# Linear attention: the next batch is normalised in the middle of a step, and gate, output projection and residual stand behind the reading of keys

## The chip, the cores and the metric

The kernel runs on one core of a Trainium2 chip. A time is the device time of one execution in microseconds (us); of several runs the median counts. A profile is one execution taken by the hardware profiler; its span reaches from the first to the last instruction.

## What is computed

`x` is 16 batches of 256 tokens of width 128, in f32. Four layers follow one another, each added to `x`: a gated linear attention, a feed-forward block with its own attention and routed experts, a softmax attention with position bias, and the feed-forward block again. The change is in the first layer alone:

```python
q = short_conv(h @ Wq); k = short_conv(h @ Wk); v = short_conv(h @ Wv)   # h = layernorm(x)
q, k = rope(q, k)
s = clip((h @ Ws).reshape(B, T, H, M), -32, 32)
z = cumlogsumexp(s, axis=0); g = exp(z_prev - z); s_norm = exp(s - z)
# step1: hk = hk * g + k s_norm;  ok = q hk;  qv = softmax(ok)
# step2: hv = hv * g + s_norm v;  o  = qv hv
o = o * rsqrt(mean(o * o, -1) + EPS) * gnorm_w
o = o * silu(h @ Wg)
x = x + o.reshape(B, T, H * hv) @ Wo
```

The kernel does not scan: over the 256 tokens of a batch it writes both scans as masked matrix products with E = exp(s), divided by the running sums of E.

## The kernel before

`x` lies in SBUF for the whole program, 256 columns per batch (two blocks of 128 tokens). Each engine has its own instruction stream, written out by hand; semaphores join them. On an engine the order of the code is the order of execution.

The first layer is a software pipeline over the batches (`gla_steps`, L246). A step works at three batches at once: the tail of batch `a` (gate, output projection, residual), the second part of `b` (reading of keys, softmax, reading of values) and the first part of `c` (normalisation, projections, rotation, keys, running sums). There are 18 steps; in 14 of them all three are there, and 14 of the 18 are run by a loop of 7 rounds with two steps each.

What the steps are made of, by the lines that the rows name:

- VectorE: `gate(a)` (L351 to L358) multiplies the output of `a` by its norm and its gate. `layer_norm(c)`: statistics (L267, L271), then, once GpSimd has raised the variance to the power -1/2 (L407, L410), `g_xn` (L275). `residual(a)` (L363) adds the projected output to `x`; its source is the right half of PSUM bank 7. `read_keys(b)` (L281 to L285) scales the scores and takes off their maximum; `clip(c)` (L290) and `silu_gate(c)` (L305) follow ScalarE's tanh; `softmax(b)` (L295 to L301) ends with `g_pv`; `silu_qk(c)` (L310, L313); masks of values (L336) and of keys (L328); `sums(c)` is the long reciprocal (L332) of the running sums, the last instruction of a step.
- TensorE: `read_keys(b)` turns E (L470) and multiplies (L483, L486); `turn_gated(a)` L582; `turn_x(c)` L503, transposes of `g_xn`; `project_out(a)` L588; `turn_keys(b)` L495; `project(c)` L511 (state and gate) and L516 (q, k, v with the convolution as four taps each); `turn_p(b)` L470 again, from `g_pv` into the whole of bank 7, so behind the residual of the same step; `sums` L530 to L532; values, rotation, keys.
- ScalarE copies between PSUM and SBUF (L426 to L434) and does the exponentials and tanh. GpSimd does only the two powers of a step (L407 to L417).

In the order of before, a step of VectorE begins with `gate(a)`, `layer_norm(c)`, `residual(a)`, `read_keys(b)`, and TensorE's goes `read_keys(b)`, `turn_gated(a)`, `turn_x(c)`, `project_out(a)`, `turn_keys(b)`, `project(c)`, `turn_p(b)`.

Of the kernel before, what the change touches and what calls it, by code (L numbers as in the profile page):

```python
# [15 lines left out]
D = 128  # L16
# [50 lines left out]
def build(nc, io):  # L67
    with ExitStack() as ctx:
# [178 lines left out]
        def gla_steps(eng, step):  # L247

            step(None, None, 0, 1)
            step(None, 0, 1, 0)  # L250
            with eng.Fori(0, B // 2 - 1) as i:
                for k in range(2):
                    step(i * 2 + k, i * 2 + (k + 1), i * 2 + (k + 2), 1 - k)
            step(B - 2, B - 1, None, 1)
            step(B - 1, None, None, 0)

        def gla_vector(dve):
# [6 lines left out]
            def layer_norm(c):  # L264
                xt = [x[:, bass.ds(c * T + t * D, D)] for t in range(TB)]
                for t in range(TB):
                    nc.vector.bn_stats(g_st[:, 6 * t:6 * t + 6], xt[t]).then_inc(G["st"].sem, 1)  # L267
                dve.wait_ge(G["st"].sem, G["st"].at(c, TB))
                dve.sem_inc(passed, 1)
                for t in range(TB):  # L270
                    nc.vector.bn_aggr(g_mv[:, 2 * t:2 * t + 2], g_st[:, 6 * t:6 * t + 6]).then_inc(G["mv"].sem, 1)  # L271
                dve.wait_ge(G["rstd"].sem, G["rstd"].at(c, 1))
                dve.wait_ge(G["mv"].sem, G["mv"].at(c, TB))
                for t in range(TB):
                    nc.vector.tensor_scalar(g_xn[:, t * D:(t + 1) * D], xt[t], g_mv[:, 2 * t:2 * t + 1],  # L275
                                            g_rs[:, t:t + 1], ALU.subtract, ALU.mult).then_inc(G["xn"].sem, 1)
# [88 lines left out]
            def step(a, b, c, r):  # L365
# [3 lines left out]
                if first:  # L369
                    layer_norm(c)  # L370
                if tail:
                    residual(a)
                if second:
                    read_keys(b, r)
                if first:
                    clip(c)
                    silu_gate(c, q)
                if second:
                    softmax(b, r)
                if first:  # L380
                    silu_qk(c)
                if second:
                    for h in range(2):
                        mask_values(b, h)
# [17 lines left out]
        def gla_gpsimd(pool):  # L402
            def step(a, b, c, r):
                if c is not None:
                    pool.wait_ge(G["mv"].sem, G["mv"].at(c, TB))
                    pool.sem_inc(passed, 1)
                    nc.gpsimd.tensor_scalar(g_ve[:, :, None], v3(g_mv[:], TB, 1, 2), EPS, None, ALU.add).then_inc(G["ve"].sem, 1)  # L407
                    pool.wait_ge(G["ve"].sem, G["ve"].at(c, 1))
                    pool.sem_inc(passed, 1)
                    nc.gpsimd.tensor_tensor(g_rs[:], g_ve[:], neg_half[:, 0:TB], ALU.pow).then_inc(G["rstd"].sem, 1)  # L410
# [10 lines left out]
        def gla_scalar(act):  # L421
            def step(a, b, c, r):
                q, tail, second, first = 1 - r, a is not None, b is not None, c is not None
                if second:
# [3 lines left out]
                    nc.scalar.copy(g_sc[:], ps[4][:]).then_inc(G["okt"].sem, 1)  # L428
                if tail:
                    act.wait_ge(G["oT"].sem, G["oT"].at(a, 1))  # L430
                    nc.scalar.copy(g_oT[:], ps[7][:, 0:T]).then_inc(G["oTs"].sem, 1)
                if first:
                    act.wait_ge(G["xT"].sem, G["xT"].at(c, 1))
                    nc.scalar.copy(g_xnT[:, PAD:], ps[3][:, 0:T]).then_inc(G["xnT"].sem, 1)  # L434
# [26 lines left out]
        def gla_tensor(pe):  # L461
# [130 lines left out]
            def step(a, b, c, r):  # L592
                q, tail, second, first = 1 - r, a is not None, b is not None, c is not None
                if second:
                    read_keys(b, r)
                if tail:
                    turn_gated(a)
                if first:
                    turn_x(c)
                if tail:  # L600
                    project_out(a)
                if second:
                    turn_keys(b)
                if first:
                    project(c)
# [1353 lines left out]
```

## Time and profile before

| | |
|---|---|
| median of 3 runs | 1893.66 us (1888.53 to 1898.19) |
| profiled execution, its own time | 1885.99 us |
| its span | 1884.1 us |
| mean granted TensorE clock | 0.869 |
| TensorE matmul busy | 1478.3 us (78%) |
| VectorE busy | 1125.5 us (60%) |
| ScalarE busy | 727.8 us (39%) |
| GpSimd busy | 578.4 us (31%) |

Busy shares are means over the whole program; the layer that is changed takes about the first 503 us of the span, of which some 27 us pass until the inputs have landed. The granted clock is TensorE's share of full speed. In a timeline the idle time of an engine ahead of an instruction stands in brackets, with what ended it. A matmul in f32 shows as two records; a transpose as one.

### The profile page before, as it was taken

To read this page: it belongs to the slowest core of one execution; us is meant where nothing else is said; L and a number is where in the kernel's file an instruction comes from. 1 tells how busy PE (TensorE), PEld (TensorE's weight loads), DVE (VectorE), ACT (ScalarE), POOL (GpSimd) and SP (SyncE) were. 2 spreads that over 40 slices of the span, in tenths; PEclk is the share of its full clock that TensorE was granted. 3 is DMA by queue.
4 is the path that set the end of the run, shared out by engine and by line. 5 is a ranking of instruction groups with operands and counts; after the bars stand their busy time and mean duration, and the time that the engine had idled before them with its cause. 6 is when DMAs were issued, how large, how long until landed. Compare 5 with 4: busy or idle time off the path is not lost.

```text
span 1884.1 us, 40497 instructions
## 1 busy us (share of the span) xinstructions
PE 1478.3 (78%) x12180; PEld 908.5 (48%) x12181; DVE 1125.5 (60%) x3020; ACT 727.8 (39%) x1508; POOL 578.4 (31%) x1059
## 2 busy tenths in 40 slices
PE   3778778778347888887597599999998888888498
PEld 2556555556224444443376255555544444444276
DVE  2667676666457877773243356555667777874243
ACT  0212212211116655564242044444446655556143
POOL 1010010110224555543144223222323555542144
PEclk9889888889559989997698589999989988999599
DMA  6000000000043343330223433333334343430221
GB/s 199 1 1 0 0 0 0 0 0 0 20 93 82 88 95 82 91 73 19 69 77 101 101 70 78 79 77 79 85 78 90 81 92 87 95 86 16 62 81 55
DMA packets 125180, 116.80 MB, mean 62 GB/s; under 512 B 17255, under 2 KB 107885, under 8 KB 125028
## 3 DMA queue, kind: packets, MB, share of 16 engines
q1 hardware_dynamic: 119396, 102.28, 23.5%
q0 software_dynamic: 5632, 12.63, 1.9%
q8 instruction: 78, 1.28, 0.3%
q14 instruction: 74, 0.61, 0.1%
HBM read 61.06 MB, written 53.65 MB: 61 GB/s over the span
## 4 chain that ended last, share of the span: by engine, by line
PE 45%; DVE 11%; issue 7%; POOL 3%; SPq 3%; DMA 3%; ACT 1%; DVEq 0%; POOLq 0%; ACTq 0%
PE ps L1329 5%; PE ps L1635 4%; PE ps L1649 4%; PE ps L1333 3%; PE ps L1273 3%; PE ps L1278 3%; PE ps L1349 3%; DVE g_e L748 2%; PE ps L1246 2%; PE ps L1640 2%; DVE a_nm L748 2%; PE ps L1363 2%; PE ps L1285 2%; PE ps L1280 1%; PE ps L1247 1%
## 5 line engine op out<-in xcount | busy, mean ns | idle before, releaser
L1153 ACT ACTIVATE a_P<-ps 128x512 f32<-128x512 f32 (+1 forms) x384 | 215.4, 565 | 262.7 <-PE ps L1300 142.3
L748 DVE TENSOR_REDUCE a_nm<-ps 128x2 f32<-128x512 f32 x256 | 168.8, 683 | 74.7 <-PE ps L1285 71.1
L752 DVE TENSOR_REDUCE g_e<-ps 128x3 f32<-128x384 f32 x256 | 138.3, 555 | 122.1 <-PE ps L1288 120.4
L748 DVE TENSOR_REDUCE g_e<-ps 128x2 f32<-128x512 f32 x256 | 168.6, 682 | 52.3 <-PE ps L1285 51.1
L1278 PE MATMUL ps<-a_ks,a_qs 54*128 54x256 bf16 x384 | 108.3, 297 | 74.0 <-DVE a_nm L748 36.3
L954 POOL TENSOR_SCALAR a_ve<-a_mv 128x2 f32<-128x2 f32 x112 | 24.6, 219 | 382.8 <-DVE a_mv L693 377.0
L1278 PEld LDWEIGHTS ps<-a_ks,a_qs 54*128 54x128 bf16 x384 | 35.7, 95 | 155.6 <-DVE a_nm L748 65.3
L414 POOL TENSOR_SCALAR g_sv<-g_ss 128x8 f32<-128x8 f32 x16 | 3.2, 197 | 345.6 <-DVE g_ss L347 345.6
L1293 PE MATMUL ps<-a_qs,a_ks 57*128 57x256 bf16 x384 | 107.1, 290 | 2.5 <-ACT a_P L1153 1.2
L1285 PE MATMUL ps<-a_ks,a_qs 54*128 54x256 bf16 x384 | 107.7, 296 | 0.0
L1300 PE MATMUL ps<-a_qs,a_ks 57*128 57x256 bf16 x384 | 105.1, 284 | 0.0
L943 POOL DMA_INDIRECT row_sorted<-a_row,a_pr x64 | 65.6, 1024 | 126.7 <-DVE a_pr L678 117.0
L1153 ACT ACTIVATE g_rt<-ps 128x512 f32<-128x512 f32 (+1 forms) x96 | 53.9, 561 | 117.7 <-PE ps L1300 73.0
L1273 PE MATMUL ps<-later_k,identb 128*128 128x256 bf16 x256 | 76.5, 301 | 20.7 <-DMA a_ks<-qk_parts 8.7
L1635 PE MATMUL ps<-m_w,g_o 128*128 x160 | 88.3, 635 | 1.6 <-issue 0.7
L957 POOL TENSOR_TENSOR a_rs<-a_ve,neg_half 128x2 f32<-128x2 f32 x112 | 82.3, 735 | 20.7 <-POOL a_ve L954 20.7
L516 PE MATMUL ps<-g_xnT,g_wc 128*128 128x256 f32 x384 | 88.4, 387 | 0.0
L516 PEld LDWEIGHTS ps<-g_xnT,g_wc 128*128 128x128 f32 x384 | 75.8, 197 | 16.9 <-issue 4.5
L1681 ACT ACTIVATE g_o<-ps,a_colsf 128x128 f32<-128x128 f32 x80 | 36.6, 457 | 114.7 <-PE ps L1627 114.7
L1273 PE MATMUL ps<-later_q,identb 128*128 128x256 bf16 x256 | 73.3, 286 | 7.8 <-DMA a_qs<-a_mT 4.5
L1158 ACT COPY g_A<-ps 128x512 f32<-128x512 f32 x96 | 56.0, 583 | 47.3 <-PE ps L1333 47.2
L1712 DVE COPY g_ek<-ps 128x512 f32<-128x512 f32 x40 | 27.7, 692 | 76.2 <-PE ps L1640 74.2
(324 smaller groups left out, 4738.0 us busy)
## 6 DMA issues: line engine op xcount, KB each, us to landing
qk_parts<-a_pt SPq DMA_DIRECT2D x192, 96.0 KB, 2.3
qk_parts<-a_pt SPq DMA_DIRECT2D x288, 64.0 KB, 2.1
a_qs<-qk_parts SPq DMA_DIRECT2D x72, 192.0 KB, 3.6
a_ks<-qk_parts SPq DMA_DIRECT2D x72, 192.0 KB, 4.2
g_A<-row_sorted SPq DMA_DIRECT2D x40, 128.5 KB
g_B<-row_sorted SPq DMA_DIRECT2D x40, 128.5 KB
g_wc<-qk_parts SPq DMA_DIRECT2D x24, 192.0 KB, 3.9
g_cw<-qk_parts SPq DMA_DIRECT2D x24, 192.0 KB, 4.4
```

The lines of the kernel that those rows point to most:

```text
L516: ins = nc.tensor.matmul(out, g_wc[:, (n * KS + s) * P:(n * KS + s + 1) * P], g_xnT[:, s:s + T], start=(s == 0), stop=(s == KS - 1))
L748: nc.vector.tensor_reduce(a_nms[r % 2].rearrange("p (t h) -> p t h", t=TB)[:, :, slot(h)], ps[h % 2][:].rearrange("p (t c) -> p t c", t=TB ...
L752: nc.vector.tensor_reduce(a_m3s[r % 2][:, 3 * slot(h):3 * slot(h) + 3], ps[h % 2][:, 0:CAUSAL].rearrange("p (t c) -> p t c", c=P), AXX, AL ...
L957: nc.gpsimd.tensor_tensor(a_rs[li][:], a_ve[li][:], neg_half[:, 0:TB], ALU.pow).then_inc(S[f"rstd{li}"].sem, 1)
L1153: nc.scalar.activation(a_P[h % NP][:, 0:W], ps[2 + h % 2][:, 0:W], ACT.Exp).then_inc(S["PT"].sem, 1)
L1273: nc.tensor.matmul(out[:, P:CAUSAL], identb[:], later[:], start=True, stop=False)
L1278: nc.tensor.matmul(out[:, 0:T], q[:, 0:P], kk, start=True, stop=True)
L1285: nc.tensor.matmul(out[:, T:2 * T], q[:, P:T], kk, start=True, stop=True).then_inc(S["S"].sem, 1)
L1293: nc.tensor.matmul(out[:, 0:T], kk[:, 0:P], q, start=True, stop=True)
L1300: nc.tensor.matmul(out[:, T:2 * T], kk[:, P:T], q, start=True, stop=True).then_inc(S["ST"].sem, 1)
L1329: nc.tensor.matmul(bank[col:col + VA, c:c + T], va[:, 0, h, :], a_P[h % NP][:, 0:T], start=True, stop=not ffn)
L1635: nc.tensor.matmul(ps[r][:], m_zT[r], m_w1[:, bass.ds(e * HID, HID)], start=True, stop=True).then_inc(M["h"].sem, 1)
```

## The change

A step is given a fourth batch, `d`, the one after `c`. Statistics and normalisation now work at `d`, one step ahead: the statistics behind `silu_gate(c)`, the normalisation behind `silu_qk(c)`. On VectorE `read_keys(b)` follows `gate(a)` at once and `residual(a)` moves behind `softmax(b)`. On TensorE `turn_x(c)` and `turn_keys(b)` go ahead of `turn_gated(a)`, and `project_out(a)` goes behind `project(c)`. ScalarE copies the turned `x` ahead of the turned output. A step that only normalises batch 0 is put ahead of the others, and the loop has 6 rounds in place of 7, with more steps written out on either side.

```diff
         def gla_steps(eng, step):
-            step(None, None, 0, 1)
-            step(None, 0, 1, 0)
-            with eng.Fori(0, B // 2 - 1) as i:
+            step(None, None, None, 0, 0)
+            step(None, None, 0, 1, 1)
+            step(None, 0, 1, 2, 0)
+            with eng.Fori(0, B // 2 - 2) as i:
                 for k in range(2):
-                    step(i * 2 + k, i * 2 + (k + 1), i * 2 + (k + 2), 1 - k)
-            step(B - 2, B - 1, None, 1)
-            step(B - 1, None, None, 0)
+                    step(i * 2 + k, i * 2 + (k + 1), i * 2 + (k + 2), i * 2 + (k + 3), 1 - k)
+            step(B - 4, B - 3, B - 2, B - 1, 1)
+            step(B - 3, B - 2, B - 1, None, 0)
+            step(B - 2, B - 1, None, None, 1)
+            step(B - 1, None, None, None, 0)
...
         def gla_vector(dve):
-            def layer_norm(c):
+            def statistics(c):
...
+            def normalise(c):
+                xt = [x[:, bass.ds(c * T + t * D, D)] for t in range(TB)]
                 dve.wait_ge(G["rstd"].sem, G["rstd"].at(c, 1))
...
                 if tail:
                     gate(a, q)
-                if first:
-                    layer_norm(c)
-                if tail:
-                    residual(a)
                 if second:
                     read_keys(b, r)
                 if first:
                     clip(c)
                     silu_gate(c, q)
+                if d is not None:
+                    statistics(d)
                 if second:
                     softmax(b, r)
+                if tail:
+                    residual(a)
                 if first:
                     silu_qk(c)
+                if d is not None:
+                    normalise(d)
...
         def gla_gpsimd(pool):
-                if c is not None:
-                    pool.wait_ge(G["mv"].sem, G["mv"].at(c, TB))
+                if d is not None:
+                    pool.wait_ge(G["mv"].sem, G["mv"].at(d, TB))
...
         def gla_scalar(act):
                     nc.scalar.copy(g_sc[:], ps[4][:]).then_inc(G["okt"].sem, 1)
+                if first:
+                    act.wait_ge(G["xT"].sem, G["xT"].at(c, 1))
+                    nc.scalar.copy(g_xnT[:, PAD:], ps[3][:, 0:T]).then_inc(G["xnT"].sem, 1)
                 if tail:
                     act.wait_ge(G["oT"].sem, G["oT"].at(a, 1))
                     nc.scalar.copy(g_oT[:], ps[7][:, 0:T]).then_inc(G["oTs"].sem, 1)
-                if first:
-                    act.wait_ge(G["xT"].sem, G["xT"].at(c, 1))
-                    nc.scalar.copy(g_xnT[:, PAD:], ps[3][:, 0:T]).then_inc(G["xnT"].sem, 1)
...
         def gla_tensor(pe):
                 if second:
                     read_keys(b, r)
+                if first:
+                    turn_x(c)
+                if second:
+                    turn_keys(b)
                 if tail:
                     turn_gated(a)
                 if first:
-                    turn_x(c)
+                    project(c)
                 if tail:
                     project_out(a)
-                if second:
-                    turn_keys(b)
-                if first:
-                    project(c)
                 if second:
                     turn_p(b)
```

What that makes of TensorE's stream, in the second step of the loop, from the end of `read_keys(b)` to `turn_p(b)`. Before (line, operation, tiles, shape; `ISA` and `REGISTER_ALU` rows belong to waits):

```order
L486 MATMUL ps<-g_A,g_E 64x128 x2
L582 MATMUL ps<-ident,g_o 128x128 x2
L500 ISA
L503 MATMUL ps<-ident,g_xn 128x128 x2
L588 MATMUL ps<-g_wo,g_oT 128x128 x2
L495 MATMUL ps<-ident,g_sc 128x128 x4
L507 REGISTER_ALU
L508 ISA
L511 MATMUL ps<-g_wsg,g_xnT 128x384 x2
L516 MATMUL ps<-g_xnT,g_wc 128x256 x12
L470 MATMUL ps<-ident,g_pv 128x128 x4
```

The same place of the changed kernel, whose lines have moved by 8 (L590 is the turn of the gated output, L596 the output projection, L519 and L524 the projections):

```order
L494 MATMUL ps<-g_A,g_E 64x128 x2
L508 ISA
L511 MATMUL ps<-ident,g_xn 128x128 x2
L503 MATMUL ps<-ident,g_sc 128x128 x4
L590 MATMUL ps<-ident,g_o 128x128 x2
L515 REGISTER_ALU
L516 ISA
L519 MATMUL ps<-g_wsg,g_xnT 128x384 x2
L524 MATMUL ps<-g_xnT,g_wc 128x256 x12
L596 MATMUL ps<-g_wo,g_oT 128x128 x2
L478 MATMUL ps<-ident,g_pv 128x128 x4
```

The turns of `x` and of the keys have come ahead of the turn of the gated output, and the output projection has gone from ahead of the projections to behind them, next to the turn of p.

VectorE's stream in the same step, behind the gate. Before:

```order
L271 BN_AGGR g_mv<-g_st 128x2 x2
L272 REGISTER_ALU
L275 TENSOR_SCALAR g_xn<-x,g_mv,g_rs 128x128 x2
L363 ISA
L363 TENSOR_TENSOR x<-x,ps 128x256
L281 TENSOR_TENSOR g_ok<-ps,g_rz 128x512
L283 TENSOR_REDUCE g_mx<-g_ok 128x8
L285 TENSOR_TENSOR g_ok<-g_ok,g_mx 128x512
L290 TENSOR_SCALAR g_sc<-ps 128x256 x2
```

In the changed kernel L281 (normalisation), L369 (residual) and L274 (statistics) stand further back, around the softmax (L301 to L307) and the product with the cosines (L319):

```order
L274 BN_AGGR g_mv<-g_st 128x2 x2
L301 TENSOR_REDUCE g_sm<-g_ek 128x8
L303 RECIPROCAL g_sm<-g_sm 128x8
L305 TENSOR_TENSOR g_ek<-g_ek,g_sm 128x512
L307 TENSOR_TENSOR g_pv<-g_ek,g_rz 128x512
L369 ISA
L369 TENSOR_TENSOR x<-x,ps 128x256
L316 SCALAR_TENSOR_TENSOR g_qkv<-g_e,ps 128x512
L318 REGISTER_ALU
L319 TENSOR_TENSOR g_qk<-g_qkv,cos 128x512
L278 REGISTER_ALU
L281 TENSOR_SCALAR g_xn<-x,g_mv,g_rs 128x128 x2
```

The statistics now run ahead of the softmax, the residual directly behind it, and the normalisation last of these, for the batch of the step to come.

## Rows read from the trace of the kernel before

**Rows 1.** Waits of TensorE, 77.5 to 447.4 us: waiting and awaited instruction, us in total, times, longest us

```profile
PE ps L582 <- DVE g_o L358: 37.3, 14, 3.0
PE ps L503 <- DVE g_xn L275: 28.7, 13, 2.3
```

**Rows 2.** Busy time by stretch: stretch, length, each engine's busy time, granted clock, DMA

```profile
77.50:447.40 369.90, 285.05 (x1613) 207.55 (x1614) 255.39 (x496) 72.72 (x169) 35.93 (x52) 0.88 0.00 0
...
450.50:455.00 4.50, 4.50 (x15) 3.27 (x14) 2.49 (x4) 0.70 (x2) 0.00 (x0) 0.50 0.00 0
...
237.00:244.00 7.00, 6.19 (x49) 4.19 (x48) 5.96 (x13) 0.98 (x3) 0.04 (x1) 1.00 0.00 0
244.50:247.40 2.90, 2.62 (x16) 1.45 (x14) 2.90 (x1) 0.24 (x1) 1.48 (x1) 0.50 0.00 0
...
486.90:503.00 16.10, 7.76 (x40) 5.04 (x40) 5.39 (x13) 0.74 (x2) 1.83 (x2) 0.50 0.00 1
```

**Rows 3.** Timeline of TensorE: start, length, line, count, [idle before, releaser]

```profile
447.33 0.44 PE L582 MATMUL ps<-ident,g_o 128*128 128x128 f32 x2 [3.04 <-DVE g_o L358]
450.07 0.69 PE L503 MATMUL ps<-ident,g_xn 128*128 128x128 f32 x2 [2.31 <-DVE g_xn L275]
450.55 1.06 PE L588 MATMUL ps<-g_wo,g_oT 128*128 128x128 f32 x4
...
452.26 2.76 PE L511 MATMUL ps<-g_wsg,g_xnT 128*128 128x384 f32 x4
454.82 5.81 PE L516 MATMUL ps<-g_xnT,g_wc 128*128 128x256 f32 x24
460.46 0.60 PE L470 MATMUL ps<-ident,g_pv 128*128 128x128 f32 x4
461.70 0.67 PE L530 MATMUL ps<-a_ks,tri 128*128 128x256 f32 x2 [0.65 <-ACT a_ks L448]
...
485.00 1.12 PE L470 MATMUL ps<-ident,g_pv 128*128 128x128 f32 x4 [5.30 <-DVE g_pv L301]
```

**Rows 4.** Timeline of VectorE over the same step and the start of the next

```profile
442.63 3.35 DVE L332 RECIPROCAL g_rz<-ps 128x512 f32<-128x512 f32 x1
...
447.19 0.48 DVE L267 BATCH_NORM_STATS2 g_st<-x 128x6 f32 x2
447.82 0.25 DVE L271 BATCH_NORM_AGGREGATE g_mv<-g_st 128x2 f32<-128x6 f32 x2 [0.15 <-DVE g_st L267]
449.41 0.60 DVE L275 TENSOR_SCALAR g_xn<-x,g_mv,g_rs 128x128 f32 x2 [1.34 <-POOL g_rs L410]
451.75 0.42 DVE L363 TENSOR_TENSOR x<-x,ps 128x256 f32 x1 [1.74 <-PE ps L588]
452.50 0.69 DVE L281 TENSOR_TENSOR g_ok<-ps,g_rz 128x512 f32<-128x512 f32 x1 [0.32 <-PE ps L495]
...
456.73 0.68 DVE L295 TENSOR_REDUCE g_sm<-g_ek 128x8 f32<-128x512 f32 x1
...
458.41 0.69 DVE L301 TENSOR_TENSOR g_pv<-g_ek,g_rz 128x512 f32<-128x512 f32 x1
...
464.12 1.02 DVE L336 TENSOR_TENSOR g_B<-ps,tri 128x384 f32<-128x384 f32 x2 [1.63 <-PE ps L464]
...
471.87 3.35 DVE L332 RECIPROCAL a_ks<-ps 128x512 f32<-128x512 f32 x1
```

**Rows 5.** Timeline of TensorE at the start of the stage

```profile
61.35 0.60 PE L470 MATMUL ps<-ident,g_pv 128*128 128x128 f32 x4
...
77.47 0.69 PE L582 MATMUL ps<-ident,g_o 128*128 128x128 f32 x2 [3.04 <-DVE g_o L358]
...
84.33 5.35 PE L516 MATMUL ps<-g_xnT,g_wc 128*128 128x256 f32 x24
89.51 0.60 PE L470 MATMUL ps<-ident,g_pv 128*128 128x128 f32 x4
```

**Rows 6.** Timeline of VectorE at the start of the stage

```profile
46.23 3.35 DVE L332 RECIPROCAL g_rz<-ps 128x512 f32<-128x512 f32 x1
```

More of the change, by code:

```diff
@@ L363, in residual, with step @@
                 nc.vector.tensor_tensor(xb, xb, ps[7][:, T:2 * T], ALU.add).then_inc(G["x"].sem, 1)
-            def step(a, b, c, r):
+            def step(a, b, c, d, r):
                 q, tail, second, first = 1 - r, a is not None, b is not None, c is not None
@@ L402, in gla_gpsimd, with step @@
         def gla_gpsimd(pool):
-            def step(a, b, c, r):
-                if c is not None:
-                    pool.wait_ge(G["mv"].sem, G["mv"].at(c, TB))
+            def step(a, b, c, d, r):
+                if d is not None:
+                    pool.wait_ge(G["mv"].sem, G["mv"].at(d, TB))
                     pool.sem_inc(passed, 1)
                     nc.gpsimd.tensor_scalar(g_ve[:, :, None], v3(g_mv[:], TB, 1, 2), EPS, None, ALU.add).then_inc(G["ve"].sem, 1)
-                    pool.wait_ge(G["ve"].sem, G["ve"].at(c, 1))
+                    pool.wait_ge(G["ve"].sem, G["ve"].at(d, 1))
                     pool.sem_inc(passed, 1)
@@ L421, in gla_scalar, with step @@
         def gla_scalar(act):
-            def step(a, b, c, r):
+            def step(a, b, c, d, r):
                 q, tail, second, first = 1 - r, a is not None, b is not None, c is not None
@@ L590, in project_out, with step @@
                 ins.then_inc(G["y"].sem, 1)
-            def step(a, b, c, r):
+            def step(a, b, c, d, r):
                 q, tail, second, first = 1 - r, a is not None, b is not None, c is not None
```

## The prediction

> **What bounds the kernel now.** I read the stage of the linear attention only, since no later line changes. First the waits of TensorE over 13 equal steps: it stands 37.3 us in front of the turn of the gated output (L582, for the gate L358) and 28.7 us in front of the turn of the next batch (L503, for the normalised rows L275) [rows 1]. Nothing else there costs it as much. From L582 of the first full step (77.47) to that of the last (447.33) are 13 steps [rows 3, 5], so a step takes (447.33 - 77.47) / 13 = 28.45 us.
>
> Then the timelines of one step, to see which chain ends last. VectorE's long reciprocal starts at 442.63; I call that 0. Gate and reciprocal together last to 4.56 (L267 starts at 447.19) [rows 4]. TensorE turns the gated output at 4.70, waits again, turns the normalised batch at 7.44, projects out at 7.92, turns the keys, and begins the projections L511 at 9.63, L516 at 12.19; at 17.83 it turns p (L470) [rows 3]. The next reciprocal starts at 471.87, 29.24 after the first [rows 4]. So the statistics, GpSimd's power and the normalisation stand in full on the path to the projections: this is what the edit goes at.
>
> Last the granted clock by stretch: over these 13 steps it is 0.88 of full, and it is 0.50 in 450.5 to 455, right where the projections begin [rows 2]. With only two levels, 0.50 (1.2 GHz) and 1.00 (2.4 GHz), 0.88 means low for (1 - 0.88) / 0.5 = 24% of 28.45 us, some 6.8 us of each step.
>
> **The change part by part.** No instruction of the steady step is added or dropped; three engines and GpSimd get another order, which I follow from the reciprocal's start.
>
> *Gate and its turn.* Unchanged: gate done at 4.56, L582 at 4.70 [rows 3, 4]. The turn of x now stands ahead of it, and of the keys too, in a time in which TensorE only waited (3.04 us in front of L582 [rows 3]); six transposes fit there. VectorE goes from the gate straight to the reading of keys.
>
> *Projections.* What is queued behind the gate's wait on TensorE is now L511 itself. Two transposes at low clock take 0.48 (450.07 to 450.55 [rows 3]); at full clock at least half, 0.24; I take 0.4, so L511 starts at 5.10. L511 took 2.56 at clock 0.50 (452.26 to 454.82 [rows 2, 3]), so 1.28 at full clock; L516 took 5.18 where nothing slowed it (84.33 to 89.51 [rows 5]). They end at 11.56.
>
> *Output projection and residual.* L588 to the residual's start took 1.20 at low clock (450.55 to 451.75 [rows 3, 4]), a bound above; half is the bound below; 0.75 taken, since the handing over does not shrink with the clock. Residual possible at 12.31 by TensorE. By VectorE: 4.56 + 4.23 from reading the keys to the row sums (452.50 to 456.73, with the waits for ScalarE inside) + 0.88 for the statistics now standing there (447.19 to 448.07) + 2.37 of softmax (456.73 to 459.10) = 12.04 [rows 4]. So TensorE is later, by 0.27 us. Residual 0.42 [rows 4], and the turn of p, which overwrites the bank the residual reads, starts at 4.56 + 0.54 + 6.46 + 0.75 + 0.42 + 0.07 of handing over = 12.80 instead of 17.83. This is the one new wait of TensorE: behind it stand sums, reading of values and rotation.
>
> *Rest of the step.* From L470 to the next reciprocal were 11.41 us (460.46 to 471.87), of which 0.65 was a wait for ScalarE's exponential (L530) [rows 3, 4]. The exponential follows the projection of values, which is now over about 1.2 us before the turn of p, so I drop the 0.65: 10.76. GpSimd's power has the softmax as cover. The normalisation, 0.60, goes in front of the value masks, where VectorE had 1.63 of idle time [rows 4]; without that cover it would cost its 0.60. GpSimd's queue has the same order as before.
>
> At full clock a step is thus 12.80 + 10.76 = 23.56, and 4.89 less than 28.45.
>
> *The two odd steps.* Batch 1 has no tail: 61.35 - 46.23 = 15.12 from reciprocal to turn of p [rows 5, 6]. Reciprocal, reading, statistics and softmax need 3.3 + 4.23 + 0.88 + 2.37 = 10.8; with some 1.3 for copies and the cold projections I put 12.1, a gain of 3.0. The last step with a tail and keys has no projection: 485.00 - 471.87 = 13.13 [rows 3, 4]; now 4.56 + 2.85 (reading without clip and gate) + 2.37 + 0.42 = 10.2, a gain of 2.9. Together 5.9.
>
> *The clock.* The trace of before cannot show the clock of the new order, and it decides a third of the gain. Bound above: always full, nothing lost. Bound below: low for 6.8 us as now, all of it over the projections, 3.4 us lost. Between the end of the matmuls that read the keys (447.33 - 3.04 = 444.29, so 1.66) and the projections remain 3.4 us of transposes and idle time, where there were 8.0 (1.66 to 9.63) [rows 3]. I take the middle, one low piece of 3.4 us per step, 1.7 lost.
>
> The row that speaks for a low piece at all: in 237 to 244 TensorE was busy 6.19 of 7.00 us at full clock, with thin matmuls and transposes, and in 244.5 to 247.4 the clock was 0.50 [rows 2]. The Trainium skill ("TensorE: Matmul & The Clock Gate", section "Why this matters for your kernels") has drops come from long idle gaps between bursts of matmuls. By that rule the new step, whose longest gap is shorter than the old, would stay at full clock, and the time would be that of the first rival. The trace disagrees at 244.5, where the engine had hardly been idle, so I give that rule's outcome a small chance.
>
> **Sum.** 14 full steps: 14 x (4.89 - 1.7) = 44.7, and 5.9: 50.6 us. The profiled execution took 1885.99 with a span of 1884.1; the median of the three runs is 1893.66, 0.4% above it. From the median: **1843 us** (1835 as a profiled run).
>
> **The rivals.**
> *Full clock throughout.* For it: shorter waits. Against: the row at 244.5. Gain 14 x 4.89 + 5.9 = 74.4: 1819.
> *As much low clock as now.* For it: the gap before the projections stays, with two waits beside it. Against: it is less than half as long. Gain 14 x (4.89 - 3.4) + 5.9 = 26.8: 1867.
> *The change doesn't do what it says.* VectorE's reciprocal and gate could be all that counts, the early normalisation hidden anyway. Against: L503 waits 2.31 behind a turn that has already taken place [rows 3]. It would give 1890 to 1894.
> *Slower.* The clock never comes back within a step, as in 486.9 to 503, where it is 0.50 for 16 us while VectorE and TensorE wait for each other [rows 2]. The projections would take 12.9 instead of 6.46, the rest of the step some 5 more (half of its 10.76): 23.56 + 11.5 = 35 us a step, 6.6 more than now, 14 x 6.6 - 5.9 = 87: 1980. It decides from 9.8 us of low clock on the path of each step, 2 x 4.89; now there are 6.8. Against it: dense projections have brought the clock back in each step so far (0.50 before 455, 5.18 for L516 in rows 5).
>
> **How the numbers follow.** Forecast 0.60 (own range 1831 to 1855, from 0.9 to 2.5 us lost to the clock, roughly), full clock 0.15, as low as now 0.17, no change 0.04, slower 0.04. A measurement of this kernel tells about 0.5% (9 us) from no change. Faster is the sum of the first three, 0.92; same 0.04; slower 0.04. The range reaches from the full-clock case to the case as low as now, 1820 to 1865.
>
> **What would show it.** A step of about 25.3 us between two turns of the gated output; L511 within half a microsecond of L582; no wait left in front of the turn of x; a new wait of TensorE of about 0.6 us in front of L470's turn, for the residual; the residual 12 to 14 us behind the reciprocal's start; no wait at the sums; a granted clock of about 0.93 over the steps. Wrong would make it: the turn of p waiting more than 2 us for the residual, a wait of the normalisation for GpSimd, or a clock below 0.85.

## The result, and the profile after

| | before | after |
|---|---|---|
| time, us, median of four runs each on one chip | 1891.1 (1887.01 to 1898.19) | 1814.01 (1810.72 to 1815.84) |
| ratio, with its 95% interval | | 0.9608 (0.9575 to 0.9641) |
| profiled execution, time and span | 1885.99, 1884.1 | 1812.66, 1810.7 |
| mean of the 14 full steps | 28.51 | 23.88 |

A full step is one in which all its batches are there. The kernel is faster, as forecast, but by more: 1814 lies under the forecast of 1843 and under the range's lower end of 1820. The profiled executions differ by 73.4 us in span. The first transpose of the next stage begins at 436.56 us instead of 508.89, so 72.3 us of it come from the stage that was changed, and 1.1 from the rest, where nothing changed.

Waits of TensorE over the full steps (waiting and awaited instruction, us in total, times, longest), which answer to [rows 1]:

```profile
PE ps L590 <- DVE g_o L364: 12.4, 12, 1.7
PE ps L478 <- DVE x L369: 9.8, 14, 0.7
```

The wait for the gate has fallen from 37.3 to 12.4 us, that for the normalised batch (28.7 us) is gone from the list, and a new one has come: the turn of p waits 0.7 us in each step for the residual.

Busy time by stretch, with the granted clock third from the end, which answers to [rows 2]:

```profile
68.60:402.90 334.30, 294.84 (x1736) 211.42 (x1736) 270.06 (x528) 79.74 (x183) 37.77 (x54) 0.93 0.00 0
73.50:76.80 3.30, 3.30 (x8) 1.97 (x7) 1.70 (x3) 1.21 (x4) 0.00 (x0) 0.50 0.02 5
94.00:97.30 3.30, 3.15 (x19) 1.76 (x16) 3.27 (x3) 0.76 (x2) 1.46 (x1) 0.50 0.00 0
```

Over the 14 full steps the clock was 0.93 of full, against 0.88. In time that is (1 - 0.93) / 0.5 x 334.3 / 14 = 3.3 us of low clock per step, close to the 3.4 that the prediction took. The next two rows lie in low pieces, stretches at a granted clock of 0.50: one from 73.5 on, one from 94 on. What lies under them is in TensorE's timeline (start, length, line, count, idle before and releaser), which answers to [rows 3, 5]: first the first turn of p, then a step whose projections are at low clock, then one with the low piece ahead of them, then a step that is free of low clock in both places, and last the turn of p of the last batch.

```profile
57.99 0.66 PE L478 MATMUL ps<-ident,g_pv 128*128 128x128 f32 x4 [0.98 <-DVE g_pv L307]
...
73.28 0.55 PE L590 MATMUL ps<-ident,g_o 128*128 128x128 f32 x2 [1.71 <-DVE g_o L364]
73.62 2.85 PE L519 MATMUL ps<-g_wsg,g_xnT 128*128 128x384 f32 x4
...
93.77 1.00 PE L491 MATMUL ps<-g_A,g_E 128*64 128x256 f32 x4 [0.56 <-DVE g_A L334]
...
98.33 0.44 PE L590 MATMUL ps<-ident,g_o 128*128 128x128 f32 x2 [0.41 <-DVE g_o L364]
98.62 1.53 PE L519 MATMUL ps<-g_wsg,g_xnT 128*128 128x384 f32 x4
...
217.42 0.44 PE L590 MATMUL ps<-ident,g_o 128*128 128x128 f32 x2 [1.69 <-DVE g_o L364]
217.71 1.53 PE L519 MATMUL ps<-g_wsg,g_xnT 128*128 128x384 f32 x4
...
224.26 0.61 PE L596 MATMUL ps<-g_wo,g_oT 128*128 128x128 f32 x4
225.58 0.63 PE L478 MATMUL ps<-ident,g_pv 128*128 128x128 f32 x4 [0.71 <-DVE x L369]
...
412.98 1.09 PE L478 MATMUL ps<-ident,g_pv 128*128 128x128 f32 x4 [3.42 <-DVE x L369]
```

From the start of L519 to that of L596 are 8.13 us in the step from 73 (81.75 - 73.62) and 6.55 in the one from 217. The step from 94 shows where the clock costs nothing: the reading of the keys (L491) takes 1.00 instead of 0.65 us, TensorE reaches the turn of the gated output later and stands 0.41 in front of it instead of 1.69, and the gate, which VectorE is still busy with, ends when it ends. In VectorE's timeline, which answers to [rows 4, 6], the reciprocal is the clock by which steps are measured:

```profile
46.15 3.35 DVE L338 RECIPROCAL g_rz<-ps 128x512 f32<-128x512 f32 x1
...
68.57 3.35 DVE L338 RECIPROCAL a_ks<-ps 128x512 f32<-128x512 f32 x1
...
212.72 3.35 DVE L338 RECIPROCAL a_ks<-ps 128x512 f32<-128x512 f32 x1
...
225.01 0.42 DVE L369 TENSOR_TENSOR x<-x,ps 128x256 f32 x1 [0.37 <-PE ps L596]
...
228.39 1.02 DVE L342 TENSOR_TENSOR g_B<-ps,tri 128x384 f32<-128x384 f32 x2 [1.12 <-PE ps L472]
...
236.13 3.35 DVE L338 RECIPROCAL g_rz<-ps 128x512 f32<-128x512 f32 x1
...
402.85 3.35 DVE L338 RECIPROCAL a_ks<-ps 128x512 f32<-128x512 f32 x1
```

The step from 212.72 lasts 23.41. The 14 steps lie in two heaps: nine at 23.1 to 23.5 and one at 23.8, and four at 24.9 to 25.1, which are those with the projections at low clock (L519 takes 2.77 to 2.85). In eight of the other ten the low piece lies over the reading of the keys (L491 at 1.00 to 1.12, in whole or in part). In one of the two that are left, the one of 23.8, the low piece begins earlier, over products of q and k that VectorE's last mask waits for (L471 at 138.70 takes 1.22 instead of 0.69); the other is the step from 212.72. The mean of the 14 is (402.85 - 68.57) / 14 = 23.88.

Three steps in a row show that the amount of low clock does not set the price (same columns as above). Two have the same clock of 0.93, and are 1.57 us apart:

```profile
164.27:189.28 25.01, 21.20 (x124) 15.19 (x124) 19.33 (x40) 5.72 (x14) 2.76 (x5) 0.93 0.00 0
189.28:212.72 23.44, 21.11 (x124) 15.01 (x124) 19.33 (x39) 5.69 (x14) 2.76 (x5) 0.93 0.00 0
212.72:236.13 23.41, 19.60 (x124) 14.27 (x124) 19.33 (x39) 5.61 (x14) 2.76 (x5) 1.00 0.00 0
```

In the first the low piece lies over the projections (L519 takes 2.77), in the second over the reading of keys (L491 takes 1.07), and the third has none. The kernel before shows the like: its 14 full steps are all at 0.88 and last between 27.8 and 29.4 us.

### The profile page after: what moved, and what is told of

Same layout as the page of the kernel before. It is cut to its first block, busy times and chain, and to the rows that moved or that the text cites. A ratio compares the mean times of both kernels' runs of the same rounds, so it can differ in the third digit from the quotient of the medians.

```text
span 1810.7 us, 40426 instructions
## 1 busy us (share of the span) xinstructions
PE 1462.1 (81%) x12180; PEld 891.7 (49%) x12181; DVE 1121.0 (62%) x3020; ACT 729.6 (40%) x1508; POOL 578.4 (32%) x1059
## 3 DMA queue, kind: packets, MB, share of 16 engines
q1 hardware_dynamic: 119396, 102.28, 24.4%
## 4 chain that ended last, share of the span: by engine, by line
PE 46%; DVE 12%; issue 8%; SPq 3%; DMA 3%; POOL 3%; ACT 2%; DVEq 0%; POOLq 0%; ACTq 0%
PE ps L1337 5%; PE ps L1643 4%; PE ps L1657 4%; PE ps L1341 3%; PE ps L1286 3%; PE ps L1281 3%; PE ps L1357 3%; DVE g_e L756 2%; PE ps L1254 2%; DVE a_nm L756 2%; PE ps L1648 2%; PE ps L1371 2%; PE ps L1293 2%; PE ps L1288 1%; PE ps L1255 1%
## 5 line engine op out<-in xcount | busy, mean ns | idle before, releaser
L756 DVE TENSOR_REDUCE a_nm<-ps 128x2 f32<-128x512 f32 x256 | 168.7, 681 | 74.4 <-PE ps L1293 70.6
L962 POOL TENSOR_SCALAR a_ve<-a_mv 128x2 f32<-128x2 f32 x112 | 24.6, 219 | 382.7 <-DVE a_mv L701 377.3
L524 PE MATMUL ps<-g_xnT,g_wc 128*128 128x256 f32 x384 | 86.5, 381 | 0.0
L524 PEld LDWEIGHTS ps<-g_xnT,g_wc 128*128 128x128 f32 x384 | 74.2, 193 | 15.6 <-issue 3.0
L1337 PE MATMUL ps<-g_pv,a_va 128*32 128x256 f32 x192 | 71.7, 461 | 0.0
```

The source lines that it names most:

```text
L524: ins = nc.tensor.matmul(out, g_wc[:, (n * KS + s) * P:(n * KS + s + 1) * P], g_xnT[:, s:s + T], start=(s == 0), stop=(s == KS - 1))
L756: nc.vector.tensor_reduce(a_nms[r % 2].rearrange("p (t h) -> p t h", t=TB)[:, :, slot(h)], ps[h % 2][:].rearrange("p (t c) -> p t c", t=TB ...
L1337: nc.tensor.matmul(bank[col:col + VA, c:c + T], va[:, 0, h, :], a_P[h % NP][:, 0:T], start=True, stop=not ffn)
```

## The experiments

Two questions were open. *What does the low clock cost?* One theory, called that of the place: it costs only where TensorE's work is what the rest of the step waits for. Its rival: half of the low time is lost wherever it falls, as the prediction reckoned; the step without it would then be some 22.2 us, and the waits removed worth more than 4.89. *Which of the two moves is the gain?* The early normalisation (statistics, power and normalisation a step ahead), or the tail's move behind the reading of keys.

All ratios are to the kernel before in runs on the same chip, with their 95% interval. "Step" is the mean of the 14 full steps in the profiled execution. The variants' line numbers lie within a few of those of the changed kernel, or of the kernel before where that was edited.

### One half of the change alone

**The early normalisation alone.** Residual, output projection and the two turns stand again where they were before, on VectorE, ScalarE and TensorE. The cut is against the changed kernel, without ScalarE's two copies:

```diff
 def gla_vector(dve):
                     gate(a, q)
+                if tail:
+                    residual(a)
                 if second:
                     read_keys(b, r)
...
                     softmax(b, r)
-                if tail:
-                    residual(a)
...
 def gla_tensor(pe):
                     read_keys(b, r)
+                if tail:
+                    turn_gated(a)
                 if first:
                     turn_x(c)
+                if tail:
+                    project_out(a)
                 if second:
                     turn_keys(b)
-                if tail:
-                    turn_gated(a)
                 if first:
                     project(c)
-                if tail:
-                    project_out(a)
```

> One half of the change alone: the next batch is normalised in the middle of a step, but the tail keeps its old place (residual and output projection ahead of the reading of keys and the projections). By rows of before the residual holds up the reading of keys until 6.75 us after the reciprocal's start, p is turned at about 14.3 and a step at full clock is 25.1 us. First theory (the low clock falls mostly under cover and costs about 0.4 us a step on the mean): some 45 us gained, ratio to before 0.976. Second theory (the clock costs about 1.7 us in each step as I had put it, and the change won more elsewhere, by less work on the path): about 27 us, ratio 0.985.

Measured: 1861.92, 0.9873 (0.9811 to 0.9936), step 26.91. TensorE's timeline of one step:

```profile
237.64 0.69 PE L590 MATMUL ps<-ident,g_o 128*128 128x128 f32 x2 [3.04 <-DVE g_o L364]
238.12 0.64 PE L511 MATMUL ps<-ident,g_xn 128*128 128x128 f32 x2
238.79 1.23 PE L596 MATMUL ps<-g_wo,g_oT 128*128 128x128 f32 x4
...
240.66 2.77 PE L519 MATMUL ps<-g_wsg,g_xnT 128*128 128x384 f32 x4
```

The 2.31 us in front of the turn of x are gone, the 3.04 in front of L590 are not, and what follows it is at low clock: L596 takes 1.23 and L519 2.77, where they take 0.61 and 1.53 in the undisturbed step above. The lower of the two expected gains is what came; that does not decide for the theory that went with it, since here the low piece lies over the projections.

**The tail alone**, statistics and normalisation left in their own step. The cut is against the kernel before:

```diff
 def gla_vector(dve):
                     gate(a, q)
                 if first:
-                    layer_norm(c)
-                if tail:
-                    residual(a)
+                    statistics(c)
+                    normalise(c)
...
                     softmax(b, r)
+                if tail:
+                    residual(a)
```

with TensorE's order reading, turn of keys, turn of the gated output, turn of x, projections, output projection.

> The other half alone: gate, then normalisation of the batch of the same step, then reading of keys; turn of keys, turn of the gated output, turn of x, projections, output projection. By rows of before the normalised rows come 7.4 us after the reciprocal's start, the projections begin at 8.6 and p is turned at 16.3 instead of 17.8; a step gains about 1.4 us, the last step with a tail 3. First theory: ratio 0.985 to 0.99, and both halves together give nearly the whole (0.961). Second theory: the halves add up to far less than the whole, since the early normalisation and the moved tail only pay together.

Measured: 1913.62, 1.0134 (1.0071 to 1.0196), step 29.48: slower than before, which no theory had said. TensorE's timeline:

```profile
230.02 0.69 PE L510 MATMUL ps<-ident,g_xn 128*128 128x128 f32 x2 [2.31 <-DVE g_xn L281]
231.36 2.90 PE L518 MATMUL ps<-g_wsg,g_xnT 128*128 128x384 f32 x4 [0.65 <-ACT g_xnT L441]
...
240.43 0.61 PE L595 MATMUL ps<-g_wo,g_oT 128*128 128x128 f32 x4
241.75 0.63 PE L477 MATMUL ps<-ident,g_pv 128*128 128x128 f32 x4 [0.71 <-DVE x L369]
```

The projections still wait 2.31 us for the normalisation, then 0.65 for ScalarE, time that the output projection used to fill. They run at 9.07 us (231.36 to 240.43, the start of the output projection) instead of 6.5, and the output projection now comes behind them. The halves give 28.51 - 26.91 = 1.6 and -1.0 us per step, both together 4.63.

### The clock held up by work that nobody reads

In these kernels TensorE multiplies during a wait, into a part of a bank that nothing reads; nothing is left out. Each product is one of these, n in a row, when the bank's last reader is done:

```diff
+            def keep_busy(b, n):
+                pe.wait_ge(G["oc"].sem, G["oc"].at(b, 1))
+                for _ in range(n):
+                    nc.tensor.matmul(ps[6][:, T:2 * T], ident[:], tri[:, 0:T], start=True, stop=True)
```

**In the changed kernel**, three ahead of the turn of the gated output.

> The changed kernel with three matmuls more in each step with a tail, in TensorE's wait for the gate; nobody reads their product. It leaves nothing out. First theory (every third step is 25.0 us instead of 23.4 because the low clock lies over its projections): no projection starts at low clock, all steps 23.4 us, some 7 us less than the changed kernel, about 1807 or ratio 0.957. Second theory (the longer steps have another cause, such as the place in the loop): steps of 25.0 us stay, ratio 0.961, or up to 0.968 if the additional matmuls delay the turn of the gated output.

Measured: 1815.03, 0.9610 (0.9562 to 0.9658), step 23.88, the same as without. The timeline:

```profile
211.96 1.04 PE L491 MATMUL ps<-a_qs,a_ks 128*64 128x256 f32 x4 [0.56 <-DVE a_qs L334]
...
215.92 1.46 PE L603 MATMUL ps<-tri,ident 128*128 128x256 f32 x6
217.22 0.38 PE L590 MATMUL ps<-ident,g_o 128*128 128x128 f32 x2
217.43 1.46 PE L519 MATMUL ps<-g_wsg,g_xnT 128*128 128x384 f32 x4
```

The steps of 25 us are gone, and all projections take 6.5, as the theory of the place said. But the low piece now lies over the reading of keys in most steps; with it the products end after the gate, and L590 stands behind them, 5.40 after the reciprocal (211.82) instead of 4.70: eleven of 14 steps take 24.0, not the 23.4 of the first theory. The run speaks for the place, and gains nothing, since the products delay the turn.

**In the kernel before**, six ahead of the turn of the gated output and four behind it.

> The kernel before with such matmuls in both waits: six ahead of the turn of the gated output, four ahead of the turn of x. No order is changed. Theory of the place: projections 6.46 instead of 8.2 us, output projection and turns 1 us less, steps of 25.8 instead of 28.5 us, 1851, ratio 0.98: more than half of what the change won would come from the clock alone. Rival (the clock over the projections costs little): under 8 us, ratio 0.996 or more.

Measured: 1865.21, 0.9884 (0.9840 to 0.9928), step 26.60. The stretch of the steps:

```profile
75.40:447.70 372.30, 342.14 (x2019) 252.35 (x2017) 273.49 (x533) 79.71 (x183) 38.47 (x56) 0.99 0.00 0
```

The clock is 0.99. No computation was moved, and the products delay nothing: in the step from 235.16 the turn of the gated output and that of x start at 4.70 and 7.44 (239.86 and 242.60), where they started before. 28.51 - 26.60 = 1.9 us per step went, less than the 2.7 of the first theory and more than its rival allowed; against the usual step of this run, 26.49 at a clock of 1.00, it is 2.0. So this is what low clock cost before, with some 6.8 us of it per step: 2.0, not half of 6.8.

**With the early normalisation alone**, six ahead of the turn of the gated output:

> a1 (the early normalisation alone) with six matmuls more per step in TensorE's wait of 3.04 us for the gate, whose product nobody reads. Nothing is left out. Theory of the place: the clock is what took the gain of a1, since each of its steps ran projections, output projection and turn of keys at low clock; with the clock held up its steps fall from 27.3 to about 24.9 us, 1829, ratio 0.968. Rival (the waits took it): steps stay at 27.3 us, ratio 0.987.

Measured: 1831.10, 0.9702 (0.9635 to 0.9769), step 25.09, clock 0.98. **With the tail alone**, one ahead of the turn of keys, four ahead of the turn of x and one behind that:

> a2 (the moved tail alone, slower than before) with one such matmul ahead of the turn of keys, four ahead of the turn of x and one behind it. Theory of the place: a2 lost to the clock what it won in waits, because its projections ran at low clock from end to end (9.07 instead of 6.46 us); with the clock held its steps fall from 29.5 to about 27 us, less than the 28.5 of before: 1870, ratio 0.99. Rival (the moved tail is slower by its waits, the residual above all): steps stay above 28.5 us, ratio 1.005 or more.

Measured: 1872.77, 0.9939 (0.9914 to 0.9963), step 27.30, clock 0.95. Both came near what the theory of the place had expected (24.9 and 27 us a step). The means still hold some low pieces, but the commonest step of each of these three runs is at a clock of 1.00, and by it the moves can be told apart: 26.49 in the order of before, 24.80 with the early normalisation alone (1.7 gained), 26.95 with the tail alone (0.5 lost, so not by the clock), 23.42 with both (3.1 gained; the clean step of the changed kernel). With the tail alone the turn of p stands 16.39 us behind the reciprocal (308.94 - 292.55), against 15.45 in the order of before (250.61 - 235.16): output projection and residual now stand between the projections and it, and the projections come hardly earlier (8.52 against 8.59). The tail's move pays only when the normalisation is out of its way.

### The waits that are left

**Projections ahead of the turn of the gated output.** With x turned early, `project(c)` needs nothing of the gate:

```diff
                     turn_keys(b)
-                if tail:
-                    turn_gated(a)
                 if first:
                     project(c)
                 if tail:
+                    turn_gated(a)
+                if tail:
                     project_out(a)
```

> The changed kernel with the projections ahead of the turn of the gated output on TensorE, so that they do not stand behind VectorE's gate. Projections begin some 2 us earlier; VectorE's chain (reciprocal, gate, reading of keys, statistics, softmax, residual) then sets the turn of p, at 12.5 us after the reciprocal's start. First theory: 0.2 us a step from this, and the 1.6 us of every third step go as well, since the gap is short and a slower projection has room: about 1804, ratio 0.955. Second theory: 0.2 us a step alone, 1811, ratio 0.9595.

Measured: 1883.75, 0.9971 (0.9941 to 1.0002), step 28.99: the whole gain lost, and no difference from the kernel before that can be told; neither expectation had it. ScalarE's and VectorE's timelines:

```profile
253.43 0.37 ACT L442 COPY g_oT<-ps 128x256 f32<-128x256 f32 x1 [7.89 <-PE ps L590]
253.70 0.63 ACT L445 ACTIVATE g_ek<-g_ok 128x512 f32<-128x512 f32 x1
254.23 0.44 ACT L450 ACTIVATE g_eg<-ps 128x128 f32<-128x128 f32 x2
```

```profile
242.97 3.35 DVE L338 RECIPROCAL a_ks<-ps 128x512 f32<-128x512 f32 x1
...
254.70 0.76 DVE L296 TENSOR_SCALAR g_sc<-ps 128x256 f32<-128x256 f32 x2 [5.04 <-ACT g_eg L450]
```

I had left ScalarE's queue as it was. Its copy of the turned gated output waits 7.89 us, now until the projections have ended, and the exponential of the keys and the gate's tanh stand behind it. VectorE stands 5.04 us in front of the clip (L296), which needs that tanh; it stood 1.03 there in the step from 212.72 of the changed kernel.

**The same, with that copy behind the exponential of the scores** on ScalarE:

```diff
-                if tail:
-                    act.wait_ge(G["oT"].sem, G["oT"].at(a, 1))
-                    nc.scalar.copy(g_oT[:], ps[7][:, 0:T]).then_inc(G["oTs"].sem, 1)
                 if second:
...
                     nc.scalar.activation(g_Es[q], g_sc[:], ACT.Exp).then_inc(G["E"].sem, 1)
+                if tail:
+                    act.wait_ge(G["oT"].sem, G["oT"].at(a, 1))
+                    nc.scalar.copy(g_oT[:], ps[7][:, 0:T]).then_inc(G["oTs"].sem, 1)
```

> As a4 (projections ahead of the turn of the gated output), and ScalarE copies the turned output behind its exponential of the scores instead of ahead of the softmax's, so that it does not hold up the softmax's exponential and the gates. The projections should begin 3.4 us after the reciprocal's start, when it has read bank 2, and end at 9.9; VectorE's chain then sets the turn of p, at 12.4 instead of 12.86. Theory of the place (the clock falls in nearly every step for some 3 us, and costs only where it lies over projections): no low piece over projections, steps of 22.9 us, 1801, ratio 0.9535. Rival (low clock costs wherever it lies): 23.4 us a step, 1808, ratio 0.957.

Measured: 1813.24, 0.9591 (0.9542 to 0.9640), step 23.90, clock 0.98. TensorE's timeline of a step that begins at 213.59, and a stretch:

```profile
217.09 1.53 PE L519 MATMUL ps<-g_wsg,g_xnT 128*128 128x384 f32 x4 [0.50 <-DVE a_ks L338]
...
225.05 0.71 PE L596 MATMUL ps<-g_wo,g_oT 128*128 128x128 f32 x4 [1.04 <-ACT g_oT L456]
226.48 0.63 PE L478 MATMUL ps<-ident,g_pv 128*128 128x128 f32 x4 [0.71 <-DVE x L369]
```

```profile
201.00:205.00 4.00, 3.60 (x12) 2.62 (x14) 2.06 (x5) 0.59 (x1) 0.00 (x0) 0.57 0.00 0
```

The mean step lies above both that were expected (22.9 and 23.4). The projections start 3.50 after the reciprocal instead of 4.99, yet the turn of p stands at 12.89, as in the changed kernel (12.86): the 1.5 us went into the turn of the gated output, which now stands behind the projections, and a wait of 1.04 for ScalarE's copy of it, so that the output projection comes at 11.46 (11.54 in the changed kernel). The clock is higher than in the changed kernel, 0.98 against 0.93, and the mean step is the same. The usual step is 23.44, and in every fourth, which takes 25.1, a low piece lies behind the projections (201 to 205), where sums and the reading of values follow one another on the path. How much low clock there is does not give its cost; where it lies does.

**The residual's bank.** The output projection writes into the left half of bank 6 instead of the right half of bank 7, so the turn of p need not wait for the residual:

```diff
-                nc.vector.tensor_tensor(xb, xb, ps[7][:, T:2 * T], ALU.add).then_inc(G["x"].sem, 1)
+                nc.vector.tensor_tensor(xb, xb, ps[6][:, 0:T], ALU.add).then_inc(G["x"].sem, 1)
...
                 pe.wait_ge(G["pv"].sem, G["pv"].at(b, 1))
-                pe.wait_ge(G["x"].sem, G["x"].at(b, 0))
...
```

> The changed kernel with the projected output in the left half of bank 6 instead of the right half of bank 7, so that the turn of p need not wait for the residual. The wait of 0.71 us in front of the turn of p goes, and p is turned when softmax ends, 12.0 us after the reciprocal's start instead of 12.86. If that wait is on the path (as the forecast had it): 0.86 us a step, 12 us, 1802, ratio 0.954. If something behind it ends last (ScalarE's exponential, VectorE's residual in front of the activations of q and k): less than 4 us, ratio 0.959 to 0.961.

Measured: 1818.56, 0.9617 (0.9564 to 0.9670), step 23.94. TensorE's timeline, two steps:

```profile
220.61 2.75 PE L519 MATMUL ps<-g_wsg,g_xnT 128*128 128x384 f32 x4
...
229.63 0.67 PE L537 MATMUL ps<-g_E,tri 128*128 128x256 f32 x2 [0.20 <-ACT g_E L456]
...
244.78 1.53 PE L519 MATMUL ps<-g_wsg,g_xnT 128*128 128x384 f32 x4
...
251.33 0.60 PE L595 MATMUL ps<-g_wo,g_oT 128*128 128x128 f32 x4
251.78 0.66 PE L478 MATMUL ps<-ident,g_pv 128*128 128x128 f32 x4
```

The wait of 0.71 is gone, and 0.20 comes back at the sums, for the exponential. A clean step, with no low piece over its projections, takes 22.95, 0.46 less than 23.41. But nine of 14 steps now have their projections at low clock (24.4 to 24.6), and the mean stays.

**The same with two unread products** ahead of the turn of the gated output:

> a6 (projected output in bank 6) with two matmuls per step in TensorE's wait for the gate, whose product nobody reads. In a6 the steps whose projections ran at full clock took 22.95 us, 0.46 less than in the changed kernel, but others took 24.4 to 24.6 and the mean was the same as before the edit. Theory of the place: with no low piece over projections nearly all steps take 22.95 to 23.4 us, 9 us less than a6, ratio 0.956. Rival (the longer steps of a6 come from the new use of bank 6, not from the clock): steps of 24.4 us stay, ratio 0.961.

Measured: 1800.85, 0.9559 (0.9526 to 0.9592), step 23.04, clock 0.97. The clean step, 22.95, is now the usual one, as the theory of the place had it.

### A version that is faster than both

It joins the other bank with an order that leaves TensorE no long wait: the gates' projection (L522 below) goes ahead of the turn of the gated output, the rest of the projections (L529) behind it; ScalarE's tanh goes ahead of the exponential of the keys; statistics and residual go behind the product with the cosines, and the normalisation between two masks of the keys.

```diff
                     turn_keys(b)
+                if first:
+                    project(c)
                 if tail:
                     turn_gated(a)
                 if first:
-                    project(c)
+                    project_qkv(c)
```

> A better version than both, from the waits that the runs left: state and gate projections ahead of the turn of the gated output, those of q, k and v behind it; ScalarE's gate tanh ahead of the softmax's exponential; projected output in bank 6, so that the turn of p doesn't wait for the residual; residual and statistics behind the activations of q and k, the normalisation between the masks of the keys. By the rows of a5 and a6 the projections end 10.3 us after the reciprocal's start, VectorE's chain without the 1.03 of waiting for the gates and the 0.9 of statistics at 10.2, and p is turned at 10.8 instead of 12.9: 21.3 us a step at full clock, some 30 us less than the changed kernel, 1784, ratio 0.944. If the clock falls over projections in each step (theory of the place, worst case, as in a1): 22.9 us a step, 1802, ratio 0.953. Rival (VectorE's sum of work is the bound by then, some 21 us and its hand-overs): 23 us a step at any clock.

Measured: 1779.11, 0.9461 (0.9420 to 0.9503), step 21.72. Stretch of the steps, and one step's timeline (reciprocal at 198.39):

```profile
68.30:372.40 304.10, 274.96 (x1736) 200.13 (x1736) 268.59 (x527) 78.46 (x183) 37.85 (x55) 0.99 0.00 0
```

```profile
201.88 1.53 PE L522 MATMUL ps<-g_wsg,g_xnT 128*128 128x384 f32 x4 [0.49 <-DVE a_ks L338]
203.25 0.38 PE L594 MATMUL ps<-ident,g_o 128*128 128x128 f32 x2
203.47 5.35 PE L529 MATMUL ps<-g_xnT,g_wc 128*128 128x256 f32 x24
...
209.10 0.60 PE L481 MATMUL ps<-ident,g_pv 128*128 128x128 f32 x4
```

TensorE waits 0.49 us in front of the projections and nowhere in these rows behind it, the turn of p stands at 10.71 instead of 12.86, and the clock is 0.99 with no unread product. The step is near the 21.3 us that were expected at full clock. VectorE is busy 268.59 of 304.10 us: it is nearly the bound now.

## Why the prediction was right or wrong

**Gate, turns, projections: right.** In the step from 212.72 the turn of the gated output comes at 4.70 (forecast 4.70), L519 at 4.99 (5.10), the output projection at 11.54 (11.56). No wait is left in front of the turn of x, and none at the sums.

**Residual and the new wait: right.** The residual comes at 12.29 (12.31), the turn of p at 12.86 (12.80), with a wait of 0.71 (about 0.6). With the output projection in another bank that wait went, and 0.46 us of a clean step with it (23.41 to 22.95).

**Rest of the step: right, slightly long.** 236.13 - 225.58 = 10.55 (10.76); normalisation hidden in front of the value masks, where 1.12 us of idle time are left. The whole step at full clock is 23.41 (23.56); the mean step is 23.88, not the 25.3 expected, for the clock.

**The odd steps: nearly.** 7.1 instead of 5.9 us: from the first reciprocal to its turn of p 57.99 - 46.15 = 11.84 (12.1, a gain of 3.3), and 0.8 more behind it, where the dropped wait at the sums was not counted for this step; the last 412.98 - 402.85 = 10.13 (10.2, a gain of 3.0).

**The clock: the step that failed.** "I take the middle, one low piece of 3.4 us per step, 1.7 lost." The amount was about right (3.3 us, clock 0.93 as written), the loss was not: 23.88 - 23.42 = 0.46 us per step. By taking half of the low time as lost, the prediction put every low piece on the path, over the projections, and no row of before stood behind that. The low piece fell there in four steps of 14; in eight of the others over the reading of the keys, and there TensorE was early for the gate anyway. The runs bear the reason out from several sides: without steps of low projections the 25 us steps go (the three unread products); a higher clock gives no shorter mean step when the low pieces lie on the path (projections first, 0.98); and in the kernel before, 6.8 us of low clock cost 2.0.

The sum, in spans: forecast 50.6; clock 14 x (1.7 - 0.46) = 17.4; clean step 14 x (23.56 - 23.42) = 2.0; odd steps 1.2; the old step at 28.51 over all 14, not 28.45, 0.8; outside these steps 1.4, of which 1.1 in the rest of the program. That makes 73.4. The medians differ by 77.1, since the profiled execution of before lies 0.3% under its median.

**The rivals.** The time is that of "full clock throughout" (74.4 gained, 1819), but the mechanism is not: the clock fell in 12 of the 14 steps onto the projections or the reading of keys, and cost 14 x 0.46 = 6.4 us. That the time still came to that of this rival is luck: terms that the sum had too small made up 5.4 us, and the median of before fell from 1893.66 to 1891.1 with its fourth run. And the range was cut at 1820, just inside that rival's time, though it had a chance of 0.15.

**The Trainium skill's rule** ("TensorE: Matmul & The Clock Gate", section "Why this matters for your kernels"), that drops come from long idle gaps between bursts, came nearer in time than my term, but the trace of the changed kernel does not agree with it as a cause. Ahead of the low piece at 93.77, from 86.5 to 93.5, TensorE was busy 6.17 of 7.00 us at full clock, and its longest wait there was 0.56:

```profile
86.50:93.50 7.00, 6.17 (x49) 4.19 (x48) 5.96 (x13) 1.00 (x3) 0.06 (x1) 1.00 0.00 0
93.50:97.30 3.80, 3.38 (x19) 1.96 (x20) 3.77 (x4) 1.09 (x3) 1.78 (x2) 0.56 0.00 0
```

What kept the clock up agrees with the rule: unread products in the waits raised it from 0.88 to 0.99 in the kernel before, and the fastest version, with shorter waits, has 0.99 without them.

**Of the 4.63 us per step** that the change brought, about 3.1 are waits (26.49 to 23.42, the usual steps at full clock) and the rest, 2.0 - 0.46 = 1.5, is clock.

**Left open.** It is not shown what makes the clock fall, nor what decides in which steps the low piece meets the projections; it moves with small shifts of the order. It is also open why the rest of the program, where no edit was made, takes 1367.3 to 1392.8 us in the profiled executions of these kernels (1375.2 before, 1374.1 after). That spread is as much as some of the edits are worth, so steps tell more here than whole times; the 1392.8 are those of the kernel before with products, whose profiled execution took 1880.73 against a median of 1865.21.

## What to carry to other kernels

A low clock costs what it lengthens on the path, not half of its time: before putting a price on it, look in the timeline at which instructions it lies over, and whether they were early for what they wait for. Two moves can be worth more together than alone, and one of them a loss by itself; move an instruction on one engine and follow its copy in the next engine's queue. Where TensorE waits in a tight chain, try to fill the wait with work that is needed (an order that does so, together with the other bank and other moves, gave 0.9461 against 0.9608 here), or with products that nobody reads (1.2% on the unchanged kernel, nothing where they delayed what stood behind them).

## What had not been expected of the hardware

Ten small products per step that nobody reads made the unchanged kernel 1.2% faster (0.9884, 0.9840 to 0.9928), by the clock alone. In the changed kernel too TensorE's clock fell to 0.50 after 7.00 us in which it had been busy for 6.17 with thin matmuls and transposes. A copy of 0.37 us that waited on ScalarE held up, through the tanh queued behind it, VectorE for 5.04 us a step: with it left in place the projections' move took back the whole gain of the change (0.9971), with it moved too the gain stood (0.9591).
